# Four more one-hot fields, tile 1's turn moved behind column 3, and long subtractions done as two halves

**Trace summary.** How to read it: one execution, slowest core, us unless ns; L and a number is a source line. 1 busy time by engine, 2 the same in 40 slices (tenths; PEclk the granted TensorE clock), 3 DMA queues, 4 the chain that set the end, 5 groups by cost and what they waited for, 6 DMA issues and landing times.

```text
span 247.9 us, 3631 instructions
## 1 busy us (share of the span) xinstructions
PE 229.2 (92%) x1284; PEld 191.2 (77%) x1284; DVE 173.6 (70%) x202; ACT 155.1 (63%) x231; POOL 122.0 (49%) x118
## 2 busy tenths in 40 slices
PE   0899989999489999999999999999999999899996
PEld 0888575547278788987878789878788988789994
DVE  3578977499458988859899775798988569723200
ACT  5937621316568894367998734599886258879022
POOL 4777778777778887787778788600000000000000
PEclk9999999999959999999999999999999999999999
DMA  6998033111123111100331111003211100000000
GB/s 176 324 375 245 7 49 66 34 43 35 30 38 65 38 38 39 36 5 7 48 67 32 39 39 27 7 11 59 43 32 33 34 7 0 1 3 0 3 0 0
DMA packets 19558, 13.22 MB, mean 53 GB/s; under 512 B 13867, under 2 KB 18379, under 8 KB 19332
## 3 DMA queue, kind: packets, MB, share of 16 engines
q1 hardware_dynamic: 15892, 12.05, 18.7%
q0 software_dynamic: 3648, 0.94, 3.4%
HBM read 10.35 MB, written 2.62 MB: 52 GB/s over the span
## 4 chain that ended last, share of the span: by engine, by line
PE 50%; POOL 20%; ACT 10%; issue 10%; DVE 8%; DMA 2%; DVEq 0%; ACTq 0%
POOL emb L392 20%; PE gz_ps L519 14%; ACT gram_sb L734 5%; PE x_ps L483 5%; PE x_ps L488 5%; PE x_ps L484 5%; PE sel_ps L455 4%; DVE prod L945 3%; ACT prod_hi L734 2%; DVE prod_lo L918 2%; PE t_ps L438 2%; PE gz_ps L509 2%; PE gz_ps L511 2%; PE gz_ps L510 2%; PE gz_ps L424 2%
## 5 line engine op out<-in xcount | busy, mean ns | idle before, releaser
L392 POOL DMA_INDIRECT emb<-tbl_dram,ids_sb x114 | 121.8, 1068 | 37.1 <-issue 34.4
L945 DVE TENSOR_TENSOR prod<-sel_ps,base_sb 128x1024 f32<-128x1024 f32 x48 | 58.4, 1219 | 9.4 <-PE sel_ps L455 7.2
L734 ACT ACTIVATE prod_hi<-prod 128x1024 fp32r<-128x1024 f32 (+1 forms) x56 | 52.1, 933 | 13.8 <-DVE prod L945 12.3
L918 DVE TENSOR_TENSOR prod_lo<-prod,prod_hi 128x1024 fp32r<-128x1024 f32 x40 | 48.8, 1220 | 14.3 <-ACT prod_hi L734 14.3
L734 ACT ACTIVATE gram_sb<-gz_ps 128x320 f32<-128x320 f32 x64 | 42.5, 771 | 4.0 <-PE gz_ps L511 4.0
L519 PEld LDWEIGHTS gz_ps<-gram_sb,w_sb 128*128 128x128 f32 x312 | 37.0, 192 | 4.1 <-ACT gram_sb L734 3.0
L519 PE MATMUL gz_ps<-gram_sb,w_sb 128*128 128x128 f32 x312 | 37.7, 276 | 1.7 <-ACT gram_sb L734 1.7
L455 PE MATMUL sel_ps<-embT,sel_r 79*128 79x512 f32 x96 | 34.1, 438 | 0.0
L483 PE MATMUL x_ps<-prod_hi,w_hi 128*128 128x512 f32 x80 | 32.5, 406 | 0.7 <-ACT prod_hi L734 0.7
L484 PE MATMUL x_ps<-prod_hi,w_lo 128*128 128x512 f32 x80 | 31.7, 397 | 0.0
L488 PE MATMUL x_ps<-prod_lo,w_hi 128*128 128x512 f32 x80 | 25.0, 394 | 0.0
(11 more groups left out here) (129 smaller groups left out, 324.7 us busy)
## 6 DMA issues: line engine op xcount, KB each, us to landing
e_dram<-emb_split SPq DMA_DIRECT2D x64, 40.0 KB
e_diag<-e_dram SPq DMA_DIRECT2D x128, 20.0 KB, 2.0
w_sb<-w_dram SPq DMA_DIRECT2D x1, 2496.0 KB, 15.1
emb<-tbl_dram,ids_sb POOLq DMA_INDIRECT x114, 2.4
wt_sb<-wt_dram SPq DMA_DIRECT2D x2, 512.0 KB
gram_sb<-tables_a_dram SPq DMA_DIRECT2D x1, 640.0 KB, 4.1
gram_sb<-tables_b_dram SPq DMA_DIRECT2D x1, 640.0 KB, 6.4
prod<-w0a_dram SPq DMA_DIRECT2D x1, 448.0 KB, 6.9
```

The source lines that it names most:

```text
L392: pool.indirect_dma_start(emb[:, tile, f * D:(f + 1) * D], None, tables[f], bass.IndirectOffsetOnAxis(ap=ids_sb[:, tile * F + f:tile * F + ...
L734: return nc.scalar.activation(o, i, ACT.Copy)
L918: return nc.vector.tensor_tensor(o, whole, hi, ALU.subtract)
L945: nc.vector.tensor_tensor(prod[:, s, :, :], sel_ps[s % 2][:, :, :], base, ALU.mult).then_inc(mult_done, 1)
```

**Starting point.**

| what | value |
|---|---|
| median of 3 runs | 249.84 us (248.84 to 250.14) |
| the profiled execution | 249.83 us, span 247.9 us, mean granted clock 0.986 |
| TensorE matmuls (PE) | 229.2 us busy, 92% of the span |
| VectorE (DVE) | 173.6 us, 70% |
| ScalarE (ACT) | 155.1 us, 63% |
| GpSimd (POOL) | 122.0 us, 49% |
| indirect DMA issues, L392 | 114, together 121.8 us |
| `prod_lo` subtractions, 128x1024, L918 | 40, mean 1220 ns |
| `x1T_lo` subtractions, 128x512, L918 | 16, mean 688 ns |

**Task.**

```python
e = jnp.stack([tbl_f[ids[:, f]] for f in range(39)], axis=1)      # 512 x 39 x 16
x, outs = e, []
for W in (W0, W1):
    inter = (x[:, :, None, :] * e[:, None, :, :]).reshape(B, last * F, D)
    x = jnp.einsum('bid,hi->bhd', inter, W)
    outs.append(x.sum(axis=-1))
z = jnp.concatenate(outs, axis=-1)
h = jnp.concatenate([z, dense_ctx], axis=1)
h = jnp.maximum(h @ W_top1 + b_top1, 0.0)
h = jnp.maximum(h @ W_top2 + b_top2, 0.0)
y = h @ W_top3
```

**Change tried.** Fields 14 to 17 of tile 1 (four of 1250 rows) are looked up with one-hot matmuls: `spread_late` and `hot_late` in the opening, `find_late`, `pick_late` and `gather_late` in tile 0. GpSimd issues four indirect DMAs less, all of tile 1. `find_batch(2)` moves from before tile 0's third `partners` to behind its step 3. Tile 1's turn moves from step -4 to behind step -1 on TensorE, ScalarE and VectorE, with its first `partners`, `multiply` and high and low parts, and the transposed rows are copied out by ScalarE and VectorE half each. The last third of its `split_emb` moves to step -1. In tiles 0 to 2 the 128x1024 low-half subtraction is issued as two of 128x512.

```diff
-SPLIT_AT = {9: [(1, 0)], 11: [(1, 1), (1, 2)], 25: [(2, 0)], ...
+SPLIT_AT = {9: [(1, 0)], 12: [(1, 1)], 25: [(2, 0)], ...
...
-    return range(max(first, LATE[tile]), end)
+    return [f for f in range(max(first, LATE[tile]), end) if tile != 1 or not SMALL - B_LATE <= f < SMALL]
...
TensorE, do_tile
-                    find_batch(2)
+                    find_late()
                     partners(tile, 2)
+                    main(tile, 0)
...
-                    if (n + 3 < 0 or not last) and n != -3:
+                    if (n + 3 < 0 or not last) and n != -3 and (tile != 1 or n not in (-2, -1)):
                         partners(tile, n + 3)
...
+                    if first and n == 3:
+                        find_batch(2)
-                    if n == -4 and not last:
+                    if n == -4 and not last and tile != 1:
                         for q in range(4):
                             transpose_emb(tile, q)
...
+                    if tile == 1 and n == -1:
+                        for q in range(4):
+                            transpose_emb(tile, q)
+                        base_rows(tile, 0)
+                        for i in range(3):
+                            partners(tile, i)
...
+            def find_late():
+                pe.wait_ge(hot_done, 4)
+                pe.wait_ge(picked_done, 5)
+                pe.wait_ge(embT_done, 3)
+                for k in range(B_LATE):
+                    o = gz_ps[k // 2][:, k % 2 * WB:(k % 2 + 1) * WB]
+                    j = NB - B_LATE + k
+                    mm = nc.tensor.matmul(o, hot_c[:, k * P:(k + 1) * P].bitcast(F32),
+                                          small_b[0:KEYS_B, j * WB:(j + 1) * WB], start=True, stop=True)
+                mm.then_inc(found_done, 1)
+            def spread_late():
+                pe.wait_ge(hot_done, 2)
+                for k in range(B_LATE):
+                    mm = spread(B_ROW + NB - B_LATE + k, KEYS_B, P, x1_ps[:, k * P:(k + 1) * P])
+                mm.then_inc(spread_late_done, 1)
...
             spread_batch(0)
-            keep_busy(1, 512, x1_ps)
-            keep_busy(1, 256, x1_ps)
+            spread_late()
+            keep_busy(1, 512, t_ps)
...
ScalarE, do_tile
+                    if tile == 1 and n == -1:
+                        take_embT(tile, 0)
+                        take_embT(tile, 2)
+                        take_base(tile, 0)
+                        products_hi(tile, 0)
...
VectorE, products_lo
-                if s < LAST:
+                if s < LAST and tile < TILES - 1:
+                    for a in range(2):
+                        o = subtract(prod_lo[:, s, a, :], prod[:, s, a, :], prod_hi[:, s, a, :].bitcast(F32))
+                    o.then_inc(lo_done, 1)
+                elif s < LAST:
...
VectorE, do_tile
+                    if first and n == 1:
+                        pick_late()
+                    if first and n == 2:
+                        gather_late()
+                    if tile == 1 and n == -1:
+                        split_emb(tile, [2])
...
+                    if tile == 1 and n == -1:
+                        take_embT(tile, 1)
+                        take_embT(tile, 3)
+                        multiply(tile, 0)
+                        multiply(tile, 1)
+                        products_lo(tile, 0)
...
+            def hot_late():
+                dve.wait_ge(spread_late_done, 1)
+                dve.wait_ge(found_done, 4)
+                equal(hot_c, x1_ps[0:KEYS_B, :], marks_sb[0:KEYS_B, 1:2]).then_inc(hot_done, 1)
+            def pick_late():
+                dve.wait_ge(found_done, 7)
+                dve.wait_ge(small_done, 7)
+                pick(gz_pair[:, :, :].rearrange("p a n -> p (a n)"), mask_c[:, :, :], B_LATE, SPAN_B)
+            def gather_late():
+                gather(fields(1, SMALL - B_LATE, B_LATE), B_LATE, SPAN_B, 7)
```

More of the change, by code:

```diff
@@ L42 @@
 B_ROW = 32
+B_LATE = 4
 KEY_ROWS = B_ROW + NB
@@ L112, in gathered @@
         return 4
-    ends = [t for batch in BATCHES for t, _, _, _ in pieces(batch)]
+    ends = [t for batch in BATCHES[0:2] for t, _, _, _ in pieces(batch)] + [1]
+    ends += [t for batch in BATCHES[2:] for t, _, _, _ in pieces(batch)]
     return 4 + len(ends) - ends[::-1].index(tile)
 T_FIRST, T_LATER, T_END = t_uses(True), t_uses(False), [("xT", -2), ("xT", -1)]
+T_SECOND = [T_LATER[2]] + T_LATER[0:2] + T_LATER[3:]
 BEGIN = -5
@@ L120 @@
 Z_BEGIN, Z_STEPS = 4, 5
-SPLIT_AT = {9: [(1, 0)], 11: [(1, 1), (1, 2)], 25: [(2, 0)], 26: [(2, 1)], 27: [(2, 2)],
+SPLIT_AT = {9: [(1, 0)], 12: [(1, 1)], 25: [(2, 0)], 26: [(2, 1)], 27: [(2, 2)],
             41: [(3, 0)], 42: [(3, 1)], 43: [(3, 2)]}
@@ L151, in t_count @@
     before = (tile - 1) * len(T_LATER) + len(T_FIRST)
-    uses = T_END if tile == TILES else T_LATER
+    uses = T_END if tile == TILES else T_SECOND if tile == 1 else T_LATER
     return before + uses.index(use) + 1
@@ L216, in build @@
         place_a = sb("place_a", [P, TILES, NA], I32)
-        place_b = sb("place_b", [P, NB], I32)
+        place_b = sb("place_b", [P, NB + B_LATE], I32)
         gram_flat = gram_sb[:, :, :].rearrange("p j b -> p (j b)")
@@ L224, in build @@
         masks = gram_flat[:, NA * WA + NB * WB + 1024:]
+        mask_c = masks[:, 448:448 + B_LATE * SPAN_B].rearrange("p (f a) -> p f a", a=SPAN_B)
         w0_sb = gram_flat[:, NA * WA:NA * WA + (CHUNKS + 1) * H]
@@ L233, in build @@
         hot_b = prod_lo_flat[0:KEYS_B, 0:NB * P]
+        hot_c = prod_lo_flat[0:KEYS_B, 0:B_LATE * P]
         hot_l = [prod_lo_flat[0:KEYS_A, 1024:2048], prod_lo_flat[0:KEYS_A, 2048:3072], x1T_hi_flat[0:KEYS_A, 0:1024]]
@@ L287, in build @@
         hot_done = sem("hot_done")
+        spread_late_done = sem("spread_late_done")
         apart_done = sem("apart_done")
@@ L417, in transpose_emb @@
                     if tile > 0:
-                        pe.wait_ge(g_taken, count(tile, SLOTS, -3 * NG))
+                        pe.wait_ge(g_taken, count(tile, SLOTS, -2 * NG if tile == 1 else -3 * NG))
                 if q == 2:
@@ L421, in transpose_emb @@
                 if q == 3 and tile > 0:
-                    pe.wait_ge(embT_done, count(tile, 3, 1))
+                    pe.wait_ge(embT_done, count(tile, 3, 2 if tile == 1 else 1))
                 for k in range(4):
@@ L429, in base_rows @@
                 t_turn(tile, ("base", c))
-                if tile == 0 and c == 0:
-                    pe.wait_ge(embT_done, 3)
+                if tile <= 1 and c == 0:
+                    pe.wait_ge(embT_done, count(tile, 3, 3))
                 nc.tensor.matmul(t_ps[:, :], selector(0), column(c), start=True, stop=True).then_inc(t_full, 1)
@@ L501, in gram @@
                 if (tile, c, g) == (0, 0, 0):
-                    pe.wait_ge(picked_done, 4 + len(BATCHES))
+                    pe.wait_ge(picked_done, 4 + len(BATCHES) + 1)
                 if tile > 0 or g > 1:
@@ L586, in do_tile @@
                             between(tile, n)
-                    if n < 0 or not last:
+                    if (n < 0 or not last) and not (first and n == 0):
                         main(tile, n)
+                    if first and n == 3:
+                        find_batch(2)
                     if last and n == -1:
                         tower1(0)
-                    if n == -3 and not last:
+                    if n == -3 and not last and tile != 1:
                         partners(tile, 0)
-                    if n == -4 and not last:
+                    if n == -4 and not last and tile != 1:
                         for q in range(4):
                             transpose_emb(tile, q)
-                    if n == -3 and not last:
+                    if n == -3 and not last and tile != 1:
                         base_rows(tile, 0)
+                    if tile == 1 and n == -1:
[4 more added lines that the diff above has]
+                            partners(tile, i)
                     if n in (SLOTS + BEGIN - 1, BEGIN):
@@ L667, in find_batch @@
                 elif i == 2:
-                    pe.wait_ge(picked_done, 5)
-                    pe.wait_ge(embT_done, 3)
+                    pe.wait_ge(picked_done, 7)
                 for k, (_, f) in enumerate(BATCHES[i]):
@@ L830, in do_tile @@
                     c, s = divmod(n, STEPS)
-                    if n + 1 < 0 or not last:
+                    if (n + 1 < 0 or not last) and not (tile == 1 and n == -1):
                         products_hi(tile, n + 1)
+                    if tile == 1 and n == -1:
+                        split_emb(tile, [2])
                     if n == BEGIN:
@@ L918, in subtract, with take_embT @@
                 return nc.vector.tensor_tensor(o, whole, hi, ALU.subtract)
-            def take_embT(q):
-                dve.wait_ge(emb_turned, min(q + 1, 3))
-                nc.vector.tensor_copy(*embT_quarter(0, q)).then_inc(embT_done, 1)
+            def take_embT(tile, q):
```

(23 more changed lines are left out.)

**Predicted.** TensorE, 92% busy, was taken as the bound except at tile 1's turn, which waits for GpSimd. Terms -6.5 + 2.4 + 2.2 + 0.4 = -1.5 us, and a little more from shorter selection waits, gave 248.1 us, range 245.2 to 250.8.

**After the run.** The kernel now needs 1.1% more time.

| | median of 18 runs | lowest to highest |
|---|---|---|
| kernel before | 249.63 us | 247.45 to 251.63 us |
| changed kernel | 253.89 us | 250.01 to 255.83 us |

The ratio is 1.011, with a 95% interval from 1.0067 to 1.0152: the kernel became slower. The ratio leaves out executions over 1.5% above the fastest, ten of the changed kernel's 18, so it is smaller than the 1.7% between the medians, 4.26 us. The executions of the changed kernel lie in steps by their mean granted clock: 250.0 to 250.9 us at 0.993, 252.3 to 252.6 at 0.979 to 0.986, 253.6 to 254.2 at 0.973, 255.2 to 255.8 at 0.966. The profiled execution took 253.91 us, with a span of 252.1 us at a mean clock of 0.973, and so stands for the median.

The account below looks back on a forecast made before the run.

Parts of the forecast that it names:

- The wait for GpSimd goes: Before tile 1's transposes: four fewer GpSimd issues (5.0 us) and about 5 us of column 3's work cover TensorE's 4.29 us idle.
- The slow clock behind that wait goes: Tile 1's sixteen transposes and the matmuls behind them: clock averaging 0.57 from 66 to 74 us, 2.2 us won back.
- the way to a slower kernel: Bunched tile 1 turn pulls the clock down, 2.2 us; with 1.5 us of stalls, 251.8 us; chance of slower 0.15.
- the 1.5 us of stalls in tile 0: In the slower case, VectorE's added picks hold up tile 0, costing 1.5 us.
- The turn's latency, 2.2 us idle: Tile 1's turn behind column 3: little other work covers its latency, so TensorE idles 2.2 us, judged from tile 0.
- The opening: Before tile 0's first transpose: spreading the four added fields costs TensorE about 0.4 us.
- The fields' work, 1.95 us in tile 0: Finding four more fields costs TensorE 1.95 us like the existing batch; with spreading, 2.4 us.
- The halved subtractions, 0.4 us: VectorE: 28 halved subtractions cost about 0.15 us each, 4.2 us, of which some 0.4 us reach the end.
- 6.5 us won: At tile 1's turn: the 4.29 us wait and 2.2 us of slow clock both go.

**Why the prediction was wrong.**

The prediction was 248.1 us, faster by 0.6%; the measured median is 253.89 us against 249.63 us, and the ratio 1.011.

**What made the kernel slower.** Moving tile 1's turn (the transposes, copies and first products ahead of its steps) behind column 3 is the main cause. With the turn alone put back the kernel took 248.49 us instead of 253.89 us, the kernel before 249.35 us beside it. With filler matmuls that kept the granted clock at full in all executions it took 249.76 us with the moved turn and 246.80 us with the turn put back. The turn's latency in its new place thus costs 2.96 us, and in the changed kernel itself the clock also falls to half behind the turn's gaps, worth 2.6 us more in the profiled execution (22.21 us from the turn's first transpose to layer 2, and 19.58 us with filler matmuls in the gaps). The second cause is the opening, whose matmuls the change rearranged: in the profiled execution the clock is at half there for about 6.9 us, behind a pause of 0.95 us, so that tile 0 started at 33.90 us instead of 31.32 us. With two filler matmuls in that pause it started at 31.51 us, and the median fell from 253.89 to 251.40 us.

**The wait for GpSimd goes: right.** The prediction had a 4.29 us wait ahead of tile 1's transposes disappear, and it did. But it counted two remedies for one wait, four issues less on GpSimd and the later turn. Either is nearly enough alone: with the turn back and only the four fields moved, 1.05 us of wait were left; with the turn moved and no field moved, none. The second remedy brought only its costs.

**The slow clock behind that wait goes: wrong, and this is the step that failed most.** The prediction took 2.2 us of slow clock as won, and put a new one at nothing. The size of the old one was about right: behind the old wait the stretch from the transposes to layer 2 took 24.21 us, against 22.24 us with the turn at the same place and the clock full, 2.0 us. The clock rose from 66 to 74 us and fell from 82 to 88 us instead. The old wait left part of its slow stretch idle (from 65.4 to 69.4 us TensorE did 0.02 us of work, at a mean clock of 0.70); the new one lies over 6.18 us of TensorE work in 6.5 us at a clock of 0.50, and costs 2.6 us. The prediction named this as the way to a slower kernel, with 2.2 us, and left it out of its sum; the 1.5 us of stalls in tile 0 that it named beside it did not come, as tile 0 grew by 1.05 us in all. A single long wait is not needed for it: the gaps are 0.15, 0.87, 1.07 and 0.32 us, with 0.63 us a little ahead of them. The Trainium skill, in "TensorE: Matmul & The Clock Gate", section "A second HAM failure mode: psum-queue depth-cycling", tells of a kernel whose short pauses between groups of matmuls made the clock fall again and again. The trace agrees: no pause in the turn was over 1.07 us, and filling them kept the clock at 1.00.

**The turn's latency, 2.2 us idle: its idle part was about right, its price was not.** TensorE waits 2.4 us inside the turn. Put back, at the full clock, the turn is cheaper by 2.96 us even though 1.04 us of wait stand ahead of it there, so by these two its new place costs about 4.0 us. In its old place the steps of column 3 are still to come and run beside its copies and first products. That 2.2 us came near the idle time is partly luck: it was 7.0 us in tile 0 less 4.8 us of work that no row gives, and in tile 0 of the kernel before TensorE has one pause of 0.44 us in that stretch.

**The opening: missed.** The prediction charged the spreading of four fields (the matmuls that copy their keys over the partitions) 0.4 us, which they take (0.44 us), and saw nothing else there. The edit of the opening's matmuls was read for what it adds and not for the stretch of half clock behind it. The profiled execution lost 2.6 us there, over half of the 4.2 us by which its span grew. The trace of before has no pause behind its sixteen 256-column finds, which took 4.36 us; the changed kernel's took 3.62 us and left one of 0.95 us. That pause doesn't seem to be the work of the edit, since the finds and VectorE's pick that ends it are the same in both kernels: with the four fields left out the finds took 4.23 us and left none, with the turn put back 4.10 us and one of 0.22 us, and with only the turn's gaps filled 3.62 us and one of 1.06 us. The shorter the finds ran in an execution, the longer was the pause. What was shown is that two filler matmuls there keep the clock full. Whether the pause brings it down, or the shorter filler behind it (one matmul of 512 columns and four of 128 in place of 768 columns), was not separated: with the turn put back the pauses were 0.22 and 0.16 us in the profiled execution, and the clock still fell for about 3.4 us.

**The fields' work, 1.95 us in tile 0: too high.** From tile 0's first transpose to the first step of its column 3 pass 29.04 us, 1.05 us more than before. With the four fields left out and the rest as changed the same stretch takes 27.84 us, so they cost 1.20 us there. The first contraction, now ahead of the fourth selection, starts 6.22 us behind the first transpose instead of 6.97 us, and the part behind it, where a batch of finds now stands, takes 1.8 us more.

**The halved subtractions, 0.4 us: too high, by what the traces show.** They were not put back alone. From layer 2 of tile 1 to the end, where many of them stand, the kernel takes 154.31 us before and 154.42 us after, 0.1 us more. A pair of halves takes 1.29 us against 1.22 us for the whole in VectorE's timeline, so about half of the 0.15 us that the single durations suggested, since by the trace the second starts before the first has ended. The Trainium skill, in "VectorE: DVE Perf Modes", section "The TRN2 errata — SBUF-src ops pay a fixed extra latency per instruction", gives (N+151)/0.96 ns for an fp32 `tensor_tensor` add of N columns. By it, as an estimate, a half takes 691 ns alone; the trace has a mean of 687 ns for the `x1T_lo` subtraction at that width, but the pair is cheaper than twice that.

The profiled execution's 4.2 us are then 2.6 from the opening, 1.05 from tile 0, 0.5 from the stretch around tile 1's turn, where the old wait and its slow clock (6.3 us) went and the turn's latency (about 4.0 us) and new slow clock (2.6 us) came, and 0.1 behind. For the stretch around the turn the prediction's terms, 6.5 us won and 2.2 us lost, gave a gain of 4.3 us: that is most of its error, and the opening's 2.6 us against 0.4 come next.

**What to carry to other kernels.**

Before you move a block that waits for a slow producer, ask what runs beside it in its new place: behind the last step of a column it has nothing to overlap with, and covering a 4.3 us wait twice saved no more than covering it once. Fill the short pauses of TensorE as carefully as the long ones, in the opening too: with 0.95 us filled by two dummy matmuls the median fell by 2.5 us. Try each part of a bundle by itself: here the rest of the change, with the turn left in its old place and the opening filled, took 246.80 us against 248.28 us for the kernel before, a gain that the moved turn hid.

**What the runs showed of the hardware that was not expected.**

- The granted clock went from 1.00 to 0.50 without any long wait: in the opening behind one pause of 0.95 us (half for about 6.9 us), in another kernel with that opening behind pauses of 0.22 and 0.16 us (about 3.4 us), and in the turn behind four of at most 1.07 us (from 82 to 88 us). With fillers in the opening it stayed at 1.00 over the whole execution in all ten runs each of two kernels, one with the turn back, where a single wait of 1.04 us was left ahead of it, and one with the turn's gaps filled too. So a pause of about 1 us does not always bring the clock down; what more it takes was not shown.
- The clock's column shows 1.00 over the first 20 us, yet the sixteen finds at 9.63 us took 3.78 us, exactly what sixteen took at 22.92 us with the clock at 0.50, and not the 2.05 us of those at 27.89 us. So that first stretch most likely ran at half speed, and the column does not show it.
- Slow stretches cost by what lies in them: one cost 2.0 us where TensorE was idle at its start, and another 2.6 us where it was busy nearly throughout.
- How long the clock is at half differs from one execution of a kernel to the next, and its times lie in steps: 250.0 to 250.9 us at a mean clock of 0.993, 253.6 to 254.2 at 0.973 and 255.2 to 255.8 at 0.966. As an estimate from the mean clocks and the spans these are 3.5, 13.6 and 17 us at half clock; the profiled execution, at 0.973, has its 6.9 and 6.5 us, and where the others were slow no trace shows. With the opening and the turn filled all ten executions lay within 0.8 us.
